# The rotated key copied to all heads by one SBUF-to-SBUF transfer in a transformer layer on one core

**Profiler page.** How to read it: one execution, slowest core, us unless ns; L and a number is a source line. 1 busy time by engine, 2 the same in 40 slices (tenths; PEclk the granted TensorE clock), 3 DMA queues, 4 the chain that set the end, 5 groups by cost and what they waited for, 6 DMA issues and landing times. The chain is left out here.

```text
span 1734.7 us, 32887 instructions
## 1 busy us (share of the span) xinstructions
PE 1633.3 (94%) x11552; PEld 1416.4 (82%) x11552; DVE 790.4 (46%) x2378; ACT 739.7 (43%) x2039; POOL 660.4 (38%) x895
## 2 busy tenths in 40 slices
PE   0889699999999999999999979999999999999998
PEld 0889688888988888898888868888888888888886
DVE  8996356766556666655676531112111111111111
ACT  5662255555555555555565532222222222222221
POOL 2886245545455544545554479302010101111110
PEclk9999899999999999999999999999999999999999
DMA  2343212222221222222122154202020101010000
GB/s 55 114 129 120 71 34 67 67 69 60 70 58 54 67 67 71 59 71 57 55 65 67 49 166 144 73 0 73 0 73 0 72 1 56 17 38 34 26 23 24
DMA packets 101413, 104.75 MB, mean 60 GB/s; under 512 B 17056, under 2 KB 75296, under 8 KB 101280
## 3 DMA queue, kind: packets, MB, share of 16 engines
q1 hardware_dynamic: 84000, 89.92, 16.8%
q10 hardware_dynamic: 17280, 13.11, 2.6%
HBM read 44.24 MB, written 33.55 MB: 45 GB/s over the span
## 5 line engine op out<-in xcount | busy, mean ns | idle before, releaser
L1233 DVE TENSOR_TENSOR wlo<-g_raw,whi 128x512 fp32r<-128x512 f32 x128 | 100.3, 784 | 544.7 <-ACT whi L1220 544.7
L1217 ACT ACTIVATE g_raw<-up_bank,b 128x512 f32<-128x512 f32 x128 | 88.2, 689 | 513.2 <-PE up_bank L584 513.2
L1026 PE MATMUL shared<-xt_hi,whi 128*128 128x256 f32 x896 | 278.2, 311 | 1.8 <-DVE xt_lo L974 1.5
L818 POOL TENSOR_SCALAR probs<-probs,recips 128x128 f32<-128x128 f32 (+1 forms) x512 | 209.6, 423 | 161.4 <-DVE recips L1007 161.4
L897 ACT ACTIVATE probs<-probs,neg_max 128x128 f32<-128x128 f32 (+1 forms) x512 | 227.4, 447 | 87.2 <-DVE neg_max L1002 85.2
L1028 PE MATMUL shared<-xt_hi,wlo 128*128 128x256 f32 x896 | 250.5, 280 | 0.0
L1027 PE MATMUL shared<-xt_lo,whi 128*128 128x256 f32 x896 | 250.2, 279 | 0.0
L1026 PEld LDWEIGHTS shared<-xt_hi,whi 128*128 128x128 f32 x896 | 169.1, 189 | 14.6 <-DVE q_work L958 7.0
L568 POOL TENSOR_TENSOR wlo<-h_sb,whi 128x512 fp32r<-128x512 f32 x14 | 18.0, 1305 | 409.7 <-ACT whi L574 409.7
L1002 DVE CUSTOM_DVE_ANT_0 probs<-up_bank,mask 128x128 f32<-128x128 f32 (+1 forms) x512 | 160.3, 350 | 28.4 <-PE up_bank L1104 25.0
L805 POOL TENSOR_TENSOR q_work<-q_work 128x512 f32<-128x512 f32 x64 | 82.1, 1282 | 238.0 <-DVE q_work L958 238.0
(11 more groups left out here) (180 smaller groups left out, 3548.7 us busy)
## 6 DMA issues: line engine op xcount, KB each, us to landing
q_t<-q_work SPq DMA_DIRECT2D x768, 32.0 KB, 1.9
mixed<-ystage SPq DMA_DIRECT2D x32, 256.0 KB, 2.1
h_dram<-h_sb SPq DMA_DIRECT2D x16, 512.0 KB, 2.8
x_dram<-x_t SPq DMA_DIRECT2D x16, 512.0 KB, 3.3
res<-h_dram SPq DMA_DIRECT2D x8, 1024.0 KB, 5.7
out<-res SPq DMA_DIRECT2D x32, 256.0 KB, 2.1
h_sb<-mixed ACTq DMA_DIRECT2D x30, 256.0 KB, 3.5
wraw<-weights ACTq DMA_DIRECT2D x10, 512.0 KB, 4.5
```

The lines of the kernel that those rows point to most:

```text
L818: ins = pool.tensor_scalar(probs[:, n % RING, cols], probs[:, n % RING, cols], recips[:, n, t:t + 1], 1.0, ALU.mult, ALU.mult)
L1026: pe.matmul(out, lh, rh, start=first and n == 0, stop=False)
```

**Starting point.**

| what | value |
|---|---|
| device time, median of 3 runs | 1740.44 us (1738.36 to 1742.17) |
| the profiled execution: its own time, its span | 1736.48 us, 1734.7 us |
| PE busy | 1633.3 us, 94% of the span |
| DVE, ACT, POOL busy | 790.4, 739.7, 660.4 us |
| Pool's copy into `k_t`, 16 times | 58.2 us, 3636 ns each |
| query transfers `q_t<-q_work`, 768 of them | 32.0 KB each, 1.9 us from issue to landing |
| first batch: `kr_s` begun and done; PE's first product with `k_t` | 197.34 and 198.07; 207.84 us |

**Task.**

```python
q_nope, q_rope = (q[..., :DH], q[..., DH:])          # DH = 32, rotated part 64
k_nope, v = (kv[..., :DH], kv[..., DH:])
k_rope = x @ Wkr                                     # one for all heads
q_rope = _apply_rope(q_rope, cos[None, :, None, :], sin[None, :, None, :])
k_rope = _apply_rope(k_rope, cos[None, :, :], sin[None, :, :])
scores = jnp.einsum('bqhd,bkhd->bhqk', q_nope, k_nope)
scores = scores + jnp.einsum('bqhd,bkd->bhqk', q_rope, k_rope)
```

**Modification.** The sync engine issues one transfer that reads the 64 x 256 sum sixteen times and writes 64 x 4096 elements (1024 KB) into `k_t`. It stands in SP's list at the place of stage KRX, ahead of the plain query rows of the next batch (stage QN). Pool keeps the addition, and waits, before it overwrites `kr_s`, for the transfer of the batch before. `kr_ready` counts 16 for each transfer.

```diff
@@ sync engine
+                if stage == "KRX":
+                    wait(sp, kr_sum, b, 1, 1)
+                    wait(sp, done["S"], b, HEADS, 0)
+                    sp.dma_start(k_t[0:ROPE, :, :], kr_s[:].unsqueeze(1).to_broadcast([ROPE, HEADS, SEQ])).then_inc(kr_ready, 16)
@@ gpsimd
                     wait(pool, kr_read, b, 1, 1)
+                    if b:
+                        pool.wait_ge(kr_ready, 16 * b)
                     pool.tensor_tensor(kr_s[:], kr_a[:], kr_b[:], ALU.add).then_inc(kr_sum, 1)
-                    wait(pool, kr_sum, b, 1, 1)
-                    wait(pool, done["S"], b, HEADS, 0)
-                    pool.tensor_scalar(k_t[0:ROPE, :, :], kr_s[:].unsqueeze(1).to_broadcast([ROPE, HEADS, SEQ]),
-                                       1.0, 0.0, ALU.mult, ALU.add).then_inc(kr_ready, 1)
@@ tensor engine
-                        wait(pe, kr_ready, b, 1, 1)
+                        pe.wait_ge(kr_ready, 16 * (b + 1))
```

**Estimate beforehand.** The prediction took PE as the bound, busy 6.00 of 6.00 us where the change acts. Its terms summed to nothing removed and 0 to 1 us added, giving 1740.5 us, with a range of 1736 to 1747.

**Effect.** Slower: a run takes 1.9% more time than it did.

| kernel | median | runs | against before |
|---|---|---|---|
| before | 1740.57 us | 1738.36 to 1742.17 | |
| changed | 1773.67 us | 1772.12 to 1776.52 | 1.0194 (95% interval 1.0181 to 1.0207) |

The change costs 33 us, about 2.1 us for each of the 16 batches. The profiled execution of the changed kernel has a span of 1770.7 us. Between Pool's first and last addition of the rotated key, 15 batches apart, the two traces have 759.3 us (197.34 to 956.63) and 790.6 us (199.50 to 990.06), so 31.3 us of the loss lie in the attention. PE was busy for 1638.3 us with the same 11552 products, 5.0 us more than before.

What follows compares the result with a forecast made beforehand.

Steps and rivals of the forecast that it cites:

- The step that failed: Sync engine's query rows behind the large transfer: held up by about half a microsecond at most, against 2.7 us of slack.
- The duration of the transfer: The new 1024 KB transfer lands 5.7 us after issue; keys arrive near 810.5, with 5 us to spare before PE.
- The first batch: Only batch with hardly any slack: 9.8 us from sum to product, 4 to spare; costs at most about 1 us once.
- PE is the bound: In the stretch holding Pool's copy, PE is busy 6.00 of 6.00 us; only PE's waits can move the time.
- Pool's 16 copies of 3.63 us: Removing these copies on Pool gains nothing: Pool stands idle 8.58 us after the copy, which ends 7.7 us before PE's product.
- The rival that was named: Transfer takes about 14 us, head 0 starts some 3 us late per batch, kernel near 1788 us; any slowdown: chance 0.14.

**Why the prediction was wrong.**

**The main cause.** The kernel became 33 us slower because, while a transfer of 1024 KB from SBUF to SBUF is under way in each batch (the 16 DMA engines were 92 to 95% busy for some 6 us of it), the sync engine's issuing of the small query transfers behind it stalls: in the thirteenth batch three of them took 1.93, 2.61 and 1.67 us to issue in place of 0.59. The eighth query transfer, the last that the batch's first head (head 0) needs on PE, was issued 4.4 us later than before (11.3 us after Pool begins the sum, not 6.9) and had 3.4 us in hand; PE starts head 0 0.24 us after it has landed, in all of the 15 batches behind the first. PE, the bound, waits 5.40 us in the first batch and 1.21 to 2.16 us in each other, 28.5 us together, and its busy time, for the same products, grew by 5.0 us. With half the bytes the same transfer cost nothing (1741.38 against 1740.5 us); with all of them written to rows that nobody waits for and Pool's copy restored it still cost 15 us (1755.9 us), of which PE's waits for head 0 were 15.1.

**The step that failed** was that the plain query rows behind the large transfer come late by next to nothing: "the rows are held up by one issue of about half a microsecond at most". I took a transfer for something that costs its issuer the time of its own issue and then runs beside the others. It also made the sync engine's next issues longer, 4.4 us in sum. This was the term with the least room, 2.7 us by my count and 3.4 by the traces, and no row behind it told what a large transfer does to the issues after it.

**The duration of the transfer** was mis-sized: 5.7 us from the nearest row, a transfer of as many bytes out of HBM, and 8.7 us measured. That alone was harmless for the keys themselves in 15 of the 16 batches: they had 11.4 us and, in the thirteenth batch, were there 9.8 us after Pool began the sum, 2.5 us before PE had finished what stands ahead of head 0. It matters through the other term, because the stall lasts until about 1 us before the large transfer has landed (0.7 to 1.3 us in the thirteenth batch of the six kernels that issue it ahead of the query rows).

**The first batch** was taken for at most 1 us once, with the keys 4 us early; it cost 5.4. The forecast let the transfer start with the sum. The sync engine was still issuing other query transfers and came to it 3.4 us later, so the keys landed some 2 us after PE could have used them, and the eighth query transfer 3.1 us after the keys.

**What held.** As forecast, PE is the bound and stays at full work beside the transfer, 2.00 of 2.00 us busy until it waits. Pool's 16 copies of 3.63 us were worth nothing: Pool's idle time behind them grew from 8.58 to 12.22 us. The rival that was named, a transfer of 14 us with late keys, gave 1788 us. The transfer was indeed longer than forecast, 8.7 us, but the loss came by another way than that rival's. Late keys were seen as the main wait only in another kernel: with the query transfers put ahead of the large one, the keys did become the wait, and the kernel took 1847.14 us.

**Which part is shown.** It is shown that the stall does not come from sharing the sync engine's queue: with ScalarE as the issuer of the large transfer the sync engine still took 2.6 us for each of two small ones (1765.69 us), and with Pool as the issuer up to 2.8 us (1770.06 us). The Trainium skill, in "DMA: Bandwidth & Descriptors", section "Issuing engines are not separate DMA queues", says that transfers initiated by the scalar, sync or gpsimd engine "will ultimately run on the same 16 DMA engines". The two runs agree: 2.6 to 2.8 us for an issue on the sync engine beside a transfer issued elsewhere.

The Trainium skill, in "DMA: Bandwidth & Descriptors", section "Queues, rings and completion order", has each DMA engine take turns between the queue rows that have work. Here the first query transfer took 6.5 us to land beside ScalarE's transfer and 7.1 us behind the sync engine's own, and landed 0.4 and 0.1 us before the large one. So if turns were taken, which no run here shows, they gave back little.

**What stays open.** Where between the sync engine and the DMA engines the issue is held was not seen. That the engines being full is the reason is argued, not shown: it rests on what the three issuers share and on the stall ending shortly before the large transfer lands. Nor is it settled why the transfer needs 8.7 us. Pieces of 4 KB in place of 1 KB saved 1.0 us, half the bytes (and so half the pieces) saved 3.6 us, and two transfers from 32 rows to 32 rows each were through in 7.4 us from the first issue. So the bytes count for more than the pieces; what the rows and the splitting count for was not tried apart. With the query rows put first the kernel lost 107 us. PE's waits for the keys make 72.1 of them and its longer busy time 37.6; the granted clock was 0.64 in the 6 us behind one of the waits, but how much of the 37.6, or of the 5.0 in the changed kernel, is the clock was not isolated.

**What to carry to other kernels.**

A transfer that replaces an engine's copy is paid for by the transfers around it. Before moving a large copy to DMA, look at what is issued in the next few microseconds, whichever engine issues the copy (here only the sync engine had small transfers to issue, and they stalled behind all three issuers), and at how much time the last of those that the bound engine needs has in hand. Such a cost has a threshold: 512 KB fitted in the 3.4 us in hand and cost nothing that the times show, 1024 KB cost 33 us. Look at the first batch by itself, where the order of issues leaves less room. And a copy on an engine that idles for 8.6 us behind it is nothing to gain.

**What the runs showed of the hardware that was not expected.**

- Issuing a 32 KB transfer on the sync engine took 0.59 us with the DMA engines at about 20% (in the kernel before, 27 of 768 took 0.96 to 1.71 us, with no transfer of 1024 KB under way), and up to 2.6 to 2.9 us with them above 90%, whichever engine had issued the large transfer. The first or the second small transfer behind it already stalled, and the stall ended about 1 us before the large one landed.
- In the stretches of 1024 KB from 64 rows to 64 rows of SBUF all traffic together was 152 to 168 GB/s, and it landed after 8.7 us; 1024 KB from HBM to 128 rows landed after 5.8 us.
- After a wait of 4.14 us on PE, with the query rows issued first, the granted clock was 0.64 over the next 6 us; in the changed kernel it was 0.51 over the 4 us around the end of the first wait (5.40 us), and 1.00 behind the wait of 1.21 us of the thirteenth batch.
